# Moving the raw features' share of the top layer from the encoder stage into the interference stage

## The chip, the cores and the metric

The kernel runs on one core of one Trainium2 chip. The metric is the device time of one execution in microseconds (us). The core has five engines that run side by side and meet only at semaphores: TensorE (PE, with its weight loads shown as PEld), VectorE (DVE), ScalarE (ACT), GpSimd (POOL) and SyncE (SP). Here SP and POOL issue the transfers.

## The reference, cut to what matters

A batch of 1024 rows goes through a tower and then a small top network. What the change touches is the join of the two:

```
h  = gelu(layernorm(x @ W1.T + b1) * g + be)          # twice: real and imaginary encoder, 2048 -> 2048
s  = h @ W2.T + b2                                    # 4 tokens of 512, twice
...                                                   # attention over the 4 tokens, output projection
R, I = complex product of each token with int_W       # interference
f[i,j] = cos(phase between token i and token j) * strength
sup    = sum over i, j of f[i,j] * (R, I)[j], divided by its norm
z      = gelu(layernorm(|measure(sup)| @ post_W.T ...))
h = concatenate([z, r_x], axis=1)                     # r_x: the raw features, 1024 x 2048
h = maximum(h @ W_top1 + b_top1, 0)                   # W_top1: 2560 x 512
```

The rows 512 to 2559 of `W_top1` meet only `r_x`, so `r_x @ W_top1[512:]` can be computed anywhere ahead of the head. It is called the top part here: 16 contraction tiles (k) of 128, 4 output tiles of 128, 2 halves of the batch, and three products each, 384 products of 128x512.

## The kernel before, in words

Every large product is made of three matmuls: each factor is split into a high part (ACT rounds it to fp32r) and a rest (DVE subtracts the high part), and hi*hi, lo*hi and hi*lo are accumulated. So each tile that PE reads costs a pass on ACT and one on DVE. The stages run one behind the other: `encoders`, `attention`, `out_proj`, `interference`, `head`.

**Encoders.** The batch is held in SBUF as `src_hi` and `src_lo` (16 k-tiles). Weights stream through a ring of 4. The work is in 17 groups g of 512 outputs; a group is 16 k-steps of 24 matmuls and fills all 8 PSUM banks. ACT evacuates the banks (`evacuate`, L217; with a square too, L213, where statistics are wanted), DVE adds them into `stats` (L294, L299), POOL stores them to `pre`. Groups 0 to 3 are the real encoder's first layer, 4 to 7 the imaginary one's, group 8 (`TOP`) is the top part, 9 to 12 and 13 to 16 are the second layers. The layer norm needs the mean over all 2048 outputs: after group 7 PE multiplies `stats` by a matrix of 1/2048 (L405, eight products), DVE makes mean and variance (L329 to L337), ACT the root, DVE the reciprocal (L341). While PE is in group 8, ACT and DVE turn the stored outputs into h, k-tile by k-tile, over the source that PE has finished with; the second h is made the same way in group 12.

**Interference.** The batch goes in 8 chunks c of 128 rows; each chunk has 4 tokens n, so 32 token tiles of 48 matmuls (L1529 to L1531). The order of each engine is written out by hand in its `chunk(c)`. `load` brings a tile to `stage` (2 slots). `split_hi` (ACT) and `split_lo` (DVE) split it, with the negated imaginary part in `a_hi` and `a_lo` (`split_neg`). PE writes R and I of token n into PSUM banks 2n and 2n+1, so the four tokens have a slot each. `take` (ACT, L1208 and L1209) squares and copies them out, DVE adds the squares (L1341), ACT makes the rough inverse root (`inverse`, L1213 and L1215), DVE refines it (`unit_vector`, L1347 to L1356), multiplies unit vectors pairwise (`pair`, L1375 to L1384) and weighs and sums them (`weigh`, `apply`). PE works in chunk c+1 while DVE is in chunk c. `s_now` (L1432) is DVE's first instruction of each chunk, which marks where one begins. The last part of the stage is the measurement of the first half of the batch: transposes (L1540) and 192 products (L1558 to L1560), whose first full run waits for `split_meas(3)` on DVE (L1366), and whose last result is added by L1504. The head follows.

## Time and profile before

| | |
|---|---|
| device time, median of 3 runs | 3034.54 us (3034.02 to 3035.92) |
| device time of the profiled execution | 3032.8 us |
| span of its profile, first to last instruction | 3031.1 us |
| PE busy | 2837.2 us, 94% |
| DVE busy | 1304.9 us, 43% |
| ACT busy | 1021.4 us, 34% |
| mean granted TensorE clock, as a share of full speed | 0.975 |

The span is 1.7 us shorter than the time of the execution it comes from. Busy shares are means over stages with different limits, so each stage is read by itself. Matmuls are pipelined, so a matmul's duration (0.39) is longer than the distance from one start to the next; distances between starts are used for cost.

### The profile page before, as it was taken

How to read it: one execution, taken by the hardware profiler on the slowest of the kernel's cores; microseconds unless marked ns; L12 is line 12 of the kernel's file. 1: busy time of each engine (PE TensorE's matmuls, PEld its weight loads, DVE VectorE, ACT ScalarE, POOL GpSimd, SP SyncE). 2: the span in 40 equal slices, each digit the busy share in tenths (PEclk: the TensorE clock that was granted, in tenths of full speed). 3: DMA queues.
4: the chain of work that ended last, by engine and by line, in shares of the span. 5: the costliest groups of instructions: out<-in, count | busy, mean ns of one | idle time of the engine just before them, and what ended most of it. 6: DMA issues, size and time to landing. Idle time of an engine off the chain costs nothing. (4 is left out here: it accounts for less than half of the span.)

```text
span 3031.1 us, 38442 instructions
## 1 busy us (share of the span) xinstructions
PE 2837.2 (94%) x14416; PEld 2323.2 (77%) x14416; DVE 1304.9 (43%) x1689; ACT 1021.4 (34%) x1463; POOL 148.8 (5%) x237
## 2 busy tenths in 40 slices
PE   8999999998999999999969999999799898897677
PEld 7888888886888888888858888888677687675565
DVE  4222221225811145111145555555433299998643
ACT  3222221222611144111143443433343454544343
POOL 3300000000100010000010000000000000000000
PEclk9999999999999999999989999999899999999888
DMA  5222211222412243221151111111277311112030
GB/s 178 74 76 76 76 59 62 76 76 76 163 56 75 76 150 113 76 76 59 48 153 56 56 55 55 55 55 42 77 216 227 132 45 53 43 61 76 28 118 14
DMA packets 161835, 253.12 MB, mean 84 GB/s; under 512 B 14946, under 2 KB 80498, under 8 KB 161524
## 3 DMA queue, kind: packets, MB, share of 16 engines
q1 hardware_dynamic: 142932, 191.50, 20.7%
q0 software_dynamic: 18848, 60.91, 5.4%
q8 instruction: 31, 0.51, 0.1%
q14 instruction: 24, 0.20, 0.0%
HBM read 177.91 MB, written 74.45 MB: 83 GB/s over the span
## 5 line engine op out<-in xcount | busy, mean ns | idle before, releaser
L386 PE MATMUL enc_acc<-enc_src_hi,enc_w_hi 128*128 128x512 f32 x2176 | 851.4, 391 | 19.7 <-DVE enc_w_lo L280 12.0
L387 PE MATMUL enc_acc<-enc_src_lo,enc_w_hi 128*128 128x512 f32 x2176 | 849.2, 390 | 0.0
L390 PE MATMUL enc_acc<-enc_src_hi,enc_w_lo 128*128 128x512 f32 x2176 | 671.7, 390 | 0.0
L280 DVE TENSOR_TENSOR enc_w_lo<-enc_w_stage,enc_w_hi 128x512 fp32r<-128x512 f32 x272 | 187.9, 692 | 1033.8 <-ACT enc_w_hi L195 1033.8
L195 ACT ACTIVATE enc_w_hi<-enc_w_stage 128x512 fp32r<-128x512 f32 x272 | 172.3, 634 | 1069.8 <-PE enc_acc L390 1068.9
L386 PEld LDWEIGHTS enc_acc<-enc_src_hi,enc_w_hi 128*128 128x128 f32 x2176 | 409.8, 188 | 112.5 <-issue 9.8
L390 PEld LDWEIGHTS enc_acc<-enc_src_hi,enc_w_lo 128*128 128x128 f32 x2176 | 409.9, 188 | 85.6
L387 PEld LDWEIGHTS enc_acc<-enc_src_lo,enc_w_hi 128*128 128x128 f32 x2176 | 409.9, 188 | 84.2
L1529 PE MATMUL int_ps<-int_w_hi,int_a_hi 128*128 128x512 f32 x512 | 205.2, 401 | 44.3 <-DVE int_a_lo L1361 44.3
L769 PE MATMUL att_ps<-att_s_hi,att_w_hi 128*128 128x512 f32 x512 | 204.2, 399 | 23.5 <-DVE att_w_lo L645 22.8
L1530 PE MATMUL int_ps<-int_w_lo,int_a_hi 128*128 128x512 f32 x512 | 203.1, 397 | 0.0
L1531 PE MATMUL int_ps<-int_w_hi,int_a_lo 128*128 128x512 f32 x512 | 202.4, 395 | 0.0
L770 PE MATMUL att_ps<-att_s_lo,att_w_hi 128*128 128x512 f32 x512 | 200.9, 392 | 0.0
L771 PE MATMUL att_ps<-att_s_hi,att_w_lo 128*128 128x512 f32 x512 | 200.6, 392 | 0.0
L1529 PEld LDWEIGHTS int_ps<-int_w_hi,int_a_hi 128*128 128x128 f32 x512 | 97.5, 190 | 72.5 <-DVE int_a_lo L1361 51.6
L769 PEld LDWEIGHTS att_ps<-att_s_hi,att_w_hi 128*128 128x128 f32 x512 | 97.1, 190 | 47.5 <-issue 23.8
L166 POOL DMA_DIRECT2D pre<-enc_out_stage x136 | 73.5, 542 | 1193.8 <-ACT enc_out_stage L217 1177.4
L981 PE MATMUL out_ps<-out_x_hi,out_w_hi 128*128 128x512 f32 x256 | 101.1, 395 | 24.7 <-DVE out_x_lo L943 24.7
L1531 PEld LDWEIGHTS int_ps<-int_w_hi,int_a_lo 128*128 128x128 f32 x512 | 97.9, 191 | 21.8
L1530 PEld LDWEIGHTS int_ps<-int_w_lo,int_a_hi 128*128 128x128 f32 x512 | 97.9, 191 | 20.8
L771 PEld LDWEIGHTS att_ps<-att_s_hi,att_w_lo 128*128 128x128 f32 x512 | 97.0, 189 | 20.6
L770 PEld LDWEIGHTS att_ps<-att_s_lo,att_w_hi 128*128 128x128 f32 x512 | 97.1, 190 | 19.1
(195 smaller groups left out, 3537.3 us busy)
## 6 DMA issues: line engine op xcount, KB each, us to landing
enc_w_stage<-w_enc SPq DMA_DIRECT2D x272, 256.0 KB, 2.6
pre<-enc_out_stage POOLq DMA_DIRECT2D x136, 256.0 KB, 2.4
enc_src_stage<-pre POOLq DMA_DIRECT2D x32, 512.0 KB, 3.6
att_stage<-pre SPq DMA_DIRECT2D x64, 256.0 KB, 4.4
mixed<-att_out_st SPq DMA_DIRECT2D x32, 512.0 KB, 3.1
out_stage<-mixed SPq DMA_DIRECT2D x128, 128.0 KB, 3.4
attn<-out_out_st SPq DMA_DIRECT2D x16, 1024.0 KB, 4.6
int_stage<-attn SPq DMA_DIRECT2D x32, 512.0 KB, 3.6
```

Source lines behind the costliest of these rows:

```text
L195: act.activation(w_hi[:, k % RING, :], w_stage[:, k % RING, :], ACT.Identity).then_inc(w_hi_done, 1)
L280: dve.tensor_tensor(w_lo[:, k % RING, :], w_stage[:, k % RING, :], w_hi[:, k % RING, :].bitcast(F32), ALU.subtract).then_inc(w_ready, 1)
L386: pe.matmul(acc[:, 2 * mt + h, :], hi, src_hi[:, k, cols], start=k == 0, stop=False)
L387: pe.matmul(acc[:, 2 * mt + h, :], hi, src_lo[:, k, cols], start=False, stop=False)
L390: last = pe.matmul(acc[:, 2 * mt + h, :], lo, src_hi[:, k, cols], start=False, stop=k == KT - 1)
L769: pe.matmul(ps[:, j, :], hi, s_hi[:, e, kt, :], start=kt == 0, stop=False)
L770: pe.matmul(ps[:, j, :], hi, s_lo[:, e, kt, :], start=False, stop=False)
L771: last = pe.matmul(ps[:, j, :], lo, s_hi[:, e, kt, :], start=False, stop=kt == DK - 1)
L981: pe.matmul(ps[:, 4 * r + mt, :], hi, x_hi[:, r, kt, :], start=kt == 0, stop=False)
L1529: pe.matmul(out, hi, wh, start=comp == RE and kt == 0, stop=False)
L1530: pe.matmul(out, hi, wl, start=False, stop=False)
L1531: last = pe.matmul(out, lo, wh, start=False, stop=comp != RE and kt == DK - 1)
```

## The change

1. *Encoders.* Group 8 goes; 16 groups stay, `TURNS = (7, 11)` are now the groups in which an h is made. The means are made one encoder at a time: `means(0)` after group 4, `means(1)` after group 8 (`MEANS = (4, 8)`), four products each; the reciprocal is cut into quarters (`invert`) that stand between weight splits of the next group. POOL stores the split source to DRAM (`top_x`, 32 transfers of 512 KB), loads the 16 weight tiles of the top part, ACT and DVE split them in groups 1 to 4 (`split_top`), and POOL stores both halves (`top_w`, 32 transfers of 256 KB).
2. *Interference.* Ahead of each token tile PE does `top_step`: 12 products of one k-tile into banks 4 to 7, which are held over 16 tiles, one half of the batch in chunks 0 to 3, the other in 4 to 7. Its operands come by `load_top`: two transfers of 512 KB into one buffer `top`, issued by SP once the step before is done (`top_used`). `take_top` empties the four banks in chunks 3 and 7, stages them in two slots of `z` and `unit`, and ACT waits until they are stored. The token tiles share two PSUM slots (banks 0 to 3, `both(n)`), and there is one buffer `neg` for the negated part, which ACT may only write once the tile before is done.
3. *DVE and ACT order in a chunk.* `prod`, `f` and `either` become three slots of `dot`; in `pair` the sum of the flags (`either`) now stands behind the sum f, in the slot that f has read. `add_squares(c, 2)` stands before `pair(c, 0)`; `negate_a` and `split_hi` have new places.
4. Semaphores are merged in `attention`, and the head reads the top part from its own tensor.

```
-    W1_GROUPS, TOP, GROUPS = 8, 8, 17
+    W1_GROUPS, GROUPS = 8, 16
+    TURNS = (7, 11)
+    MEANS = (4, 8)
+    TOP_AT = (4, 7, 10, 13)
...
+            def means(e):
+                pe.wait_ge(summed, 64 * (e + 1))
+                pe.wait_ge(bank_free, 8 * MEANS[e] + 8 + 4)
                 for i in range(2):
                     for h in range(2):
-                        pe.matmul(acc[:, 4 * e + 2 * i + h, :], mean_w[:, :],
+                        pe.matmul(acc[:, 2 * i + h, :], mean_w[:, :], stats[:, e, i, h * HALF:(h + 1) * HALF],
+                                  start=True, stop=True).then_inc(stats_mm, 1)
+                pe.wait_ge(stats_dve, 8 * e + 3)
...
+            def load_top(c, n):
+                if not first(c) or n > 0:
+                    sp.wait_ge(top_used, NT * c + n)
+                half, row = c // 4, (c % 4) * NT + n
+                sp.dma_start(top[:, 0, :, :].bitcast(F32),
+                             scratch["top_x"][row, :, :, half * HALF:(half + 1) * HALF].rearrange("s p b -> p s b")
+                             ).then_inc(top_in, 16)
+                sp.dma_start(top[:, 1, :, :].bitcast(F32), scratch["top_w"][row].rearrange("s p d -> p s d")
+                             ).then_inc(top_in, 16)
...
+            def negate_a(c, n):
                 act.wait_ge(a_split, NT * c + n + 1)
-                act.activation(a_lo[:, n % 2, NEG, :], a_lo[:, n % 2, IM, :].bitcast(F32), ACT.Identity,
+                if not first(c) or n:
+                    act.wait_ge(ready, NT * c + n)
+                act.activation(neg[:, :, :], a[:, n % 2, :, IM, :].bitcast(F32), ACT.Identity,
                                scale=-1.0).then_inc(neg_done, 1)
...
+            def take_top(half):
+                act.wait_ge(top_used, TILES // 2 * (half + 1))
+                for mt in range(DK):
+                    act.activation((z, unit)[mt // 2][:, mt % 2, NT - 1, :], ps[:, 4 + mt, :], ACT.Identity,
+                                   bias=keep["top_bias"][:, mt:mt + 1]).then_inc(top_out, 1)
+                act.wait_ge(top_stored, 32 * (half + 1))
...
+            def top_step(c, n, begin, end):
+                pe.wait_ge(top_in, 32 * (NT * c + n + 1))
+                if begin and not first(c):
+                    pe.wait_ge(top_out, DK)
+                for mt in range(DK):
+                    cols = slice(mt * P, (mt + 1) * P)
+                    hi, lo = top[:, 1, 0, cols], top[:, 1, 1, cols]
+                    pe.matmul(ps[:, 4 + mt, :], hi, top[:, 0, 0, :], start=begin, stop=False)
+                    pe.matmul(ps[:, 4 + mt, :], hi, top[:, 0, 1, :], start=False, stop=False)
+                    step = pe.matmul(ps[:, 4 + mt, :], lo, top[:, 0, 0, :], start=False, stop=end)
+                step.then_inc(top_used, 1)
...
                 for n in range(NT):
-                    R, I = ps[:, 2 * n, :], ps[:, 2 * n + 1, :]
+                    top_step(c, n, isinstance(c, int) and c % 4 == 0 and n == 0,
+                             isinstance(c, int) and c % 4 == 3 and n == 3)
+                    R, I = both(n)[:, 0, :], both(n)[:, 1, :]
```

On ACT, in a middle chunk of the interference, from the inverse root of token 3 to the cosine weight of token 3. Before (the two `int_a_hi` rows are the split of the next tile and its negated part, `int_a_lo` is `split_neg`):

```order
L1213 ACTIVATE int_unit<-int_w 128x512
L1215 ACTIVATE int_unit<-int_unit 128x512
L1235 ACTIVATE int_sup<-int_sup,int_norm 128x1024
L1197 ACTIVATE int_a_hi<-int_stage 128x1024
L1198 ACTIVATE int_a_hi<-int_stage 128x512
L1202 ACTIVATE int_a_lo<-int_a_lo 128x512
L1221 ACTIVATE int_w<-int_f,int_s_now 128x512
```

The same place in the changed kernel, in chunk 3, where `take_top` (L1335) stands in front of `take(3, 3)`; L1323 is `negate_a(4, 0)`, L1317 `split_hi(4, 1)`:

```order
L1349 ACTIVATE int_w<-int_dot,int_s_now 128x512
L1335 ACTIVATE int_z<-int_ps,keep_top_bias 128x512 x2
L1335 ACTIVATE int_unit<-int_ps,keep_top_bias 128x512 x2
L1329 ACTIVATE int_unit<-int_ps 128x2x512
L1330 ACTIVATE int_z<-int_ps 128x2x512
L1341 ACTIVATE int_unit<-int_w 128x512
L1343 ACTIVATE int_unit<-int_unit 128x512
L1323 ACTIVATE int_neg<-int_a 128x1024
L1317 ACTIVATE int_a<-int_stage 128x1024
L1363 ACTIVATE int_sup<-int_sup,int_norm 128x1024
L1349 ACTIVATE int_w<-int_dot,int_s_now 128x512
```

The negation has moved in between the inverse root and the next tile's split, and is now one instruction of 1024 elements. In the other chunks the L1335 rows are missing and the rest is the same.

On DVE, one `pair` of the interference, before (the flags are added between the products and their sum):

```order
L1375 TENSOR_TENSOR int_prod<-int_unit 128x1024
L1377 TENSOR_TENSOR int_either<-int_is_zero 128x512
L1381 TENSOR_TENSOR int_f<-int_prod 128x512
L1384 TENSOR_TENSOR int_f<-int_f,int_either 128x512
```

And in the changed kernel, with `add_squares(c, 2)` (L1467) in front of the first pair of a chunk:

```order
L1467 SCALAR_TENSOR_TENSOR int_w<-int_unit 128x512
L1508 TENSOR_TENSOR int_dot<-int_unit 128x1024
L1511 TENSOR_TENSOR int_dot<-int_dot 128x512
L1514 TENSOR_TENSOR int_dot<-int_is_zero 128x512
L1516 TENSOR_TENSOR int_dot<-int_dot 128x512
```

Each of the four now follows one whose result it needs, or whose input it overwrites.

## Rows read from the trace of the kernel before

**Rows 1.** The page: busy us, share and instructions of each engine.

```profile
PE 2837.2 (94%) x14416; PEld 2323.2 (77%) x14416; DVE 1304.9 (43%) x1689; ACT 1021.4 (34%) x1463; POOL 148.8 (5%) x237
```

**Rows 2.** Windows of the encoders: length, busy us of each engine, granted clock, DMA share.

```profile
715.30:736.40 21.10, 9.91 (x17) 4.06 (x17) 14.34 (x19) 7.45 (x11) 3.22 (x6) 0.78 0.23 92
736.40:762.00 25.60, 23.42 (x86) 18.72 (x87) 21.31 (x12) 8.01 (x9) 2.45 (x5) 0.84 0.29 103
762.00:1523.00 761.00, 761.00 (x3359) 630.20 (x3358) 200.64 (x229) 195.31 (x274) 49.05 (x92) 1.00 0.27 88
```

**Rows 3.** Timeline of PE, group 7 to 8: start, us, what.

```profile
714.62 0.61 PE L390 MATMUL enc_acc<-enc_src_hi,enc_w_lo 128*128 128x512 f32 x2
721.71 9.89 PE L405 MATMUL enc_acc<-enc_stats,enc_mean_w 128*128 128x512 f32 x16 [6.47 <-DVE enc_stats L299]
736.39 0.80 PE L386 MATMUL enc_acc<-enc_src_hi,enc_w_hi 128*128 128x512 f32 x1 [4.78 <-DVE enc_stats L334]
...
757.29 0.50 PE L386 MATMUL enc_acc<-enc_src_hi,enc_w_hi 128*128 128x512 f32 x1 [2.18 <-DVE enc_w_lo L280]
```

**Rows 4.** Timeline of ACT at the end of group 7.

```profile
711.06 0.69 ACT L213 ACTIVATE enc_square<-enc_acc,enc_group_bias 128x512 f32<-128x512 f32 x1 [0.49 <-PE enc_acc L390]
711.64 0.68 ACT L217 ACTIVATE enc_out_stage<-enc_acc,enc_group_bias 128x512 f32<-128x512 f32 x1
```

**Rows 5.** Timeline of DVE after group 7.

```profile
728.21 1.23 DVE L329 COPY enc_stats<-enc_acc 128x1024 f32<-128x1024 f32 x1 [6.55 <-PE enc_acc L405]
```

**Rows 6.** Windows of two interference chunks, cut where DVE begins them.

```profile
2429.80:2481.00 51.20, 51.20 (x224) 41.91 (x224) 49.30 (x66) 25.99 (x35) 0.00 (x0) 1.00 0.13 43
...
2636.90:2688.80 51.90, 46.33 (x192) 36.99 (x191) 49.56 (x68) 25.86 (x37) 0.00 (x0) 0.96 0.16 50
```

**Rows 7.** Timeline of DVE in a middle chunk.

```profile
2584.92 0.17 DVE L1432 TENSOR_SCALAR int_s_now<-keep_strength 128x16 f32 x1
...
2603.36 2.19 DVE L1396 SCALAR_TENSOR_TENSOR int_w<-int_f,int_s_now,int_w 128x512 f32<-128x512 f32 x3
...
2636.88 0.17 DVE L1432 TENSOR_SCALAR int_s_now<-keep_strength 128x16 f32 x1
...
2640.09 1.23 DVE L1375 TENSOR_TENSOR int_prod<-int_unit 128x1024 f32<-128x1024 f32 x1
2641.23 0.42 DVE L1377 TENSOR_TENSOR int_either<-int_is_zero 128x512 bf16<-128x512 bf16 x1
2641.57 0.69 DVE L1381 TENSOR_TENSOR int_f<-int_prod 128x512 f32<-128x512 f32 x1
2642.29 0.69 DVE L1384 TENSOR_TENSOR int_f<-int_f,int_either 128x512 f32<-128x512 f32 x1
2642.90 0.68 DVE L1341 SCALAR_TENSOR_TENSOR int_w<-int_unit 128x512 f32<-128x512 f32 x1
...
2644.94 0.69 DVE L1350 TENSOR_TENSOR int_w<-int_w,int_unit 128x512 f32<-128x512 f32 x1 [0.90 <-ACT int_unit L1215]
```

**Rows 8.** Timeline of ACT in the same chunk.

```profile
2629.27 1.04 ACT L1197 ACTIVATE int_a_hi<-int_stage 128x1024 fp32r<-128x1024 f32 x1
...
2643.61 0.63 ACT L1213 ACTIVATE int_unit<-int_w 128x512 f32<-128x512 f32 x1 [5.46 <-DVE int_w L1341]
```

**Rows 9.** Timeline of PE, first product of the interference stage.

```profile
2392.84 0.80 PE L1529 MATMUL int_ps<-int_w_hi,int_a_hi 128*128 128x512 f32 x1 [12.07 <-DVE int_a_lo L1361]
```

**Rows 10.** Timeline of DVE, end of the interference stage.

```profile
2740.81 0.17 DVE L1432 TENSOR_SCALAR int_s_now<-keep_strength 128x16 f32<-128x16 f32 x1
...
2803.89 0.16 DVE L1432 TENSOR_SCALAR int_s_now<-keep_strength 128x16 f32<-128x16 f32 x1
...
2832.10 1.22 DVE L1366 TENSOR_TENSOR int_w_lo<-int_stage,int_w_hi 128x1024 fp32r<-128x1024 f32 x1
...
2876.73 0.69 DVE L1504 TENSOR_TENSOR int_amp<-int_amp,int_im_sq 128x512 f32<-128x512 f32 x1 [10.19 <-ACT int_amp L1260]
```

**Rows 11.** DMA issues: size of each, us from issue to landing.

```profile
attn<-out_out_st SPq DMA_DIRECT2D x16, 1024.0 KB, 4.6
```

More of the change, by code:

```diff
@@ new lines, in store_x @@
+            def store_x(k):
+                for part, tile in enumerate((src_hi, src_lo)):
+                    pool.dma_start(scratch["top_x"][k, part], tile[:, k, :].bitcast(F32)).then_inc(x_stored, 16)
+            pool.wait_ge(src_ready, KT)
+            for g in range(MEANS[0]):
+                store(g)
+                load_top(4 * g)
+                load_top(4 * g + 1)
+                for k in range(4 * g, 4 * g + 4):
+                    store_x(k)
+                store_top(4 * g)
+                load_top(4 * g + 2)
+                store_top(4 * g + 1)
+                load_top(4 * g + 3)
+                store_top(4 * g + 2)
+                store_top(4 * g + 3)
@@ L188, in _ @@
+            for i in range(2):
+                pool.wait_ge(top_stored[i], 16 * KT)
+            pool.wait_ge(x_stored, 32 * KT)
         @block.scalar
@@ new lines, in _ @@
+            for e, turn in enumerate(TURNS):
+                read_means(e)
+                if e == 0:
+                    add_stats(MEANS[0], 1, range(4, 8))
+                g = MEANS[e] + 1
+                for k in range(EARLY, KT):
+                    split_w(g, k)
+                    if 6 <= k < 10:
+                        invert(e, k - 6)
+                for k in range(EARLY):
+                    split_w(g + 1, k)
+                if e == 0:
+                    add_stats(g, 1)
+                g = MEANS[e] + 2
+                group(g, False)
+                if e == 0:
+                    add_stats(g, 1)
+                g = turn
@@ L1270, in chunk @@
-                if not first(c):
                     norm_inverse(c - 1)
-                if exists(c, 0):
-                    split_hi(*ahead(c, 0))
+                begin_weights(c, 1)
+                if isinstance(c, int) and c % 4 == 3:
+                    take_top(c // 4)
                 take(c, 3)
-                if exists(c, 0):
-                    split_neg(*ahead(c, 0))
-                if last:
-                    x_part(IM)
-                begin_weights(c, 1)
-                inverse(c, 3)
+                inverse(c, 3)
@@ L1281, in chunk @@
+                if not last(c):
+                    negate_a(c + 1, 0)
+                    split_hi(c + 1, 1)
+                else:
+                    for t in range(M_TILES):
+                        split_meas(t)
+                    x_part(RE)
                 if not first(c):
                     scale_sup(c - 1)
-                if last:
+                begin_weights(c, 3)
+                if last(c):
+                    x_part(IM)
                     split_meas(2)
+                    split_meas(3)
@@ L1311, in _ @@
                 act.activation(w3_hi[:, t, :, :], stage[:, t % 2, :, :], ACT.Identity).then_inc(hi_done, 1)
-            for n in range(2):
-                split_hi(0, n + 2)
-                split_neg(0, n + 2)
-                take(0, n)
-                inverse(0, n)
-            split_hi(1, 0)
-            split_neg(1, 0)
+            split_hi(0, 2)
+            take(0, 0)
+            negate_a(0, 1)
+            inverse(0, 0)
+            take(0, 1)
+            inverse(0, 1)
+            negate_a(0, 2)
+            split_hi(0, 3)
             chunk(0)
-            with act.Fori(1, CHUNKS - 2) as c:
+            with act.Fori(1, 3) as c:
                 chunk(c)
-            chunk(CHUNKS - 2)
-            split_meas(0)
-            split_meas(1)
-            x_part(RE)
+            chunk(3)
+            with act.Fori(4, CHUNKS - 1) as c:
+                chunk(c)
             chunk(CHUNKS - 1)
@@ L1451, in chunk @@
                 weigh(c, 1)
+                add_squares(c, 3)
                 weigh(c, 2)
-                if last:
-                    split_meas(2)
+                if not first(c):
+                    norm_refine(c - 1)
+                if not last(c):
+                    split_lo(c + 1, 1)
+                else:
+                    split_meas(0)
+                    split_meas(1)
                 unit_vector(c, 3)
-                if exists(c, 1):
-                    split_lo(*ahead(c, 1))
-                if last:
-                    split_meas(3)
+                if last(c):
+                    x_rest(RE)
                 pair(c, 3)
@@ L1486, in _ @@
             dve.wait_ge(quarter_set, 3)
-            for n in range(2):
-                split_lo(0, n + 2)
-                add_squares(0, n)
+            split_lo(0, 2)
+            add_squares(0, 0)
             unit_vector(0, 0)
-            split_lo(1, 0)
+            add_squares(0, 1)
+            split_lo(0, 3)
             chunk(0)
-            with dve.Fori(1, CHUNKS - 2) as c:
+            with dve.Fori(1, CHUNKS - 1) as c:
                 chunk(c)
-            chunk(CHUNKS - 2)
-            split_meas(0)
-            split_meas(1)
-            x_rest(RE)
             chunk(CHUNKS - 1)
```

470 lines of the change are left out of this document (269 added, 201 removed).

## The prediction

> **What bounds the kernel now.** I read the page first: PE is busy 94% of the span [rows 1], so a change of the order of work pays only where PE stands or runs at the low clock. Two places matter. In the encoders the windows show PE without a gap at the full clock from 762 to 1523: 3359 products in 761 us, 0.2266 us each [rows 2], so a group of 384 is 87.0 us. Between groups 7 and 8 it stands: the last product of group 7 starts at 714.85 and the first of group 8 at 736.39 [rows 3]. In the interference the first chunks are PE's (51.2 us busy of 51.2), the later ones are not: 192 products need 43.5 us, the chunk lasts 51.9 [rows 6]. DVE is what it waits for: its chunk begins at 2584.92 and the next at 2636.88, 51.96 us, with one wait of 0.90 in it [rows 7]. So PE has some 8 us to spare in each later chunk, and 12 products ahead of each tile (4 x 12 x 0.2266 = 10.9 us a chunk) fill that and go 2.4 us beyond it: PE's floor becomes 240 x 0.2266 = 54.4 us.
>
> **Encoders: what goes.** Group 8: 87.0 us. The stall for both means: 736.39 - 715.2 = 21.2. The half-rate stretches after it: the window behind it has a mean clock of 0.84 in 25.6 us, that is 8.2 us at 1.2 GHz instead of 2.4, in which half the products are lost: 4.1. In the same window PE waits 2.2 for a weight split [rows 3], since the two reciprocals hold DVE; they are now cut into quarters between splits. Together 114.5 us.
>
> **Encoders: what comes.** *means(0)*, after group 4. Its banks 0 to 3 are free when ACT has done eight evacuations: they begin at 711.06, 4.1 ahead of the group's end, and step by 0.57 [rows 4], so 0.5 after the end. Eight products took 9.9 us, some of it at the low clock (mean 0.78) [rows 2, 3]; four at the full clock are between 2.5 and 4.9, I take 3.6, and DVE can copy after two, 1.8. Copy, square and subtraction are 1.26 each (1.23 and a hand-over) [rows 5], 3.8. PE goes on 0.5 + 1.8 + 3.8 = 6.1, say 6.2 after the end. Each group with squares costs PE 1.2 anyway (16 evacuations x 0.57 = 9.1 end 5.1 after the end, the eighth pair of banks is wanted after 4.1), and this pause contains it: 5.1 net. Behind `means(0)` on DVE stand four banks' sums, which hold the squares of banks 6 and 7 on ACT until about 9.8; PE wants them at 6.2 + 4.1 = 10.3. *means(1)*, after group 8, has no squares ahead: 5.6. Group 7's evacuation is no longer inside a stall: 1.1. The clock: in the old kernel a stand of 2.2 us at 757 was followed by products at the low clock, and the two restarts cost 2.0 each (half of 4.1). I charge 1.8 for each of the two pauses: 3.6. Sum 15.4 (bounds 10 and 20). Encoders: -114.5 + 15.4 = **-99**.
>
> On the clock the Trainium skill, "TensorE: Matmul & The Clock Gate", HAM oscillation, has the clock fall after PE has stood for a whole idle window, so that a pause as short as these would keep it. The row at 757.29 speaks against it. By the page the encoders' gain would be 103 instead of 99.
>
> The transfers and splits of the top part are hidden in groups 1 to 4. ACT is held in front of `split_top` until POOL's load has landed, but a weight split is wanted only one ring turn later (4 x 5.44 us), and DVE is busy about a quarter of the time in such a stretch (201 of 761 us [rows 2]). If that cover failed it would cost some us in each of four groups.
>
> **Interference, steady chunk.** DVE's own work: 51.96 - 0.90 (the squares of token 2 are now added ahead of a pair, so the root is ready) = 51.06. `pair` is 2.81 from start to start [rows 7], with the flags in the shadow of the product. In the new order the chain is product 1.26, sum 0.72, flags 0.45, sum 0.61 = 3.04: +0.23, six times, +1.4. So 52.4. Two waits on ACT come on top. (a) After `add_squares(c, 3)` ACT does the root 0.67 + 0.63, then `negate_a(c+1, 0)` 0.95 (1024 elements as the 1.04 of [rows 8], less the overlap) and `split_hi(c+1, 1)` 1.04, 3.4 with hand-overs; DVE has only `weigh(c, 2)` (two of the three in 2.19 [rows 7]) and the norm between, 1.8: wait 1.6. (b) After `add_squares(c+1, 1)` the same chain of 3.4 stands against `apply(c, 3)`, two of 1.2: wait 1.0. Sum 55.0; counted through instruction by instruction, with the overlaps of the rows, 54.7. I take 54.8.
>
> PE is coupled to this by one buffer and two slots. Measured from DVE's chunk start: `negate_a(c+1, 2)` is done at 52.6, PE needs it 36 products (8.2) into tile 2. From there PE runs 2.7, then 13.6 a tile; it comes to the same point 54.4 later, 0.4 ahead of need. So PE, DVE and ACT close within half a us of each other, and the chunk is 54.8 with PE at 99%. Tile 3 ends at 14.2 in the next chunk, ACT takes it at 14.9.
>
> **Chunks 3 and 7.** Behind `take_top` on ACT wait `take(c, 3)`, the root, the negation, the split, and through them DVE. Four evacuations 2.3 us, then 1 MB to DRAM, which takes 4.6 to land [rows 11], 7.4 with issue; DVE had 1.8 to spare: **+5.6** in chunk 3.
>
> **Start.** The first product was at 2392.84 [rows 9]; now 1 MB of `top` is queued behind the first tiles, 2 us more. `load_top(0, 1)` stands on SP behind the four weight tiles and the tiles 2 and 3: PE waits about 4 more. Two slots instead of four mean that DVE's chunk 0 starts near 2434 and meets PE late: with 7 tiles x 13.6 from the first product, chunk 1 begins at about 2494.5, where it was 2481.0 [rows 6]: +13.5.
>
> **End.** Before, from the start of chunk 6 (2740.8) to that of chunk 7 (2803.9) were 63.1 us, and 72.8 to the last sum at 2876.7; its last 43.4 us are the products that start when DVE has `split_meas(3)` done at 2833.3 [rows 10]. Now chunk 7 starts straight after chunk 6, but PE ends its last tile 14.2 into it, and `take_top` (with 2 MB of `sup` loads queued behind its stores, 9 us) pushes `add_squares(7, 3)` to 25.1. Then on DVE: weigh 1.4, norm 0.4, two meas splits to 30.5, unit vector 3.1, `x_rest(RE)` 2.2, two pairs 6.1, weigh 0.8, a split 1.2, apply 1.2, `x_rest(IM)` 2.2, the last split 1.2: 48.4. The end is at 48.4 + 43.1 = 91.5 after the start of chunk 7.
>
> Chunk 1 to the end: 6 x 54.8 + 5.6 + 91.5 = 425.9, ending at 2494.5 + 425.9 = 2920.4 against 2876.7: **+43.7**. The head is as before. Total: -99 + 44 = -55. The profiled execution's 3032.8 becomes 2977.8; the median of the runs is 1.7 above it, so **2979.5**.
>
> **The rivals.**
>
> *A. Everything closes better.* The chunk is PE's 54.4, the clock does not fall after the short pauses (-3.6), the start costs half (-6). For it: the sums of DVE leave 2 us. Time about 2967. Chance 0.15.
>
> *B. The three-way coupling is looser.* Each wait on ACT moves DVE, DVE moves `take`, `take` moves PE; where two waits fall one behind the other rather than side by side, both are paid. Those of (a) and (b) again, 2.6, would make the chunk 57.4: 7 x 2.6 = 18, and 2998. For it: PE has 0.4 of slack. Against it: each wait was placed by rows. Chance 0.2.
>
> *C. Single buffer exposed, slower than before.* `top` is one buffer: its load starts only when a step is done and has one tile, 48 x 0.2266 = 10.9 us. If the pair of transfers takes L to land, a chunk is 4 x (L + 2.7). This passes 54.8 at L = 11.0, and the change loses when it gains back 55 over 8 chunks, 61.7 a chunk: L = 12.7. The 4.6 of 1 MB [rows 11] speak against it; for it, SP issues these loads in one queue with the tile loads and the `sup` store, each behind a wait. At L = 13 the time is 3045. Chance 0.04. The Trainium skill (its first page, Best Practices) wants buffers doubled so that transfers overlap with compute, which a single `top` goes against.
>
> *D. The encoders give less.* Groups 1 to 4 stand on the top part's splits, or the means' pauses are near the old 10 each: +10 to +15, 2992. Chance 0.11.
>
> **How the numbers follow.** The forecast has 0.5, A 0.15, B 0.2, C 0.04, D 0.11. The forecast's own bounds: encoders +5 and -5, chunk 0.7 each way (5), start and end 4 each: some 9 together. The range from 2963 to 3000 takes in most of A, B and D. 0.2% is 6 us, about what a measurement can tell from no change: faster above that 0.94, same 0.02, slower 0.04.
>
> **What the profile will show.** PE's pause after group 4 and after group 8 near 6 us each and no wait in groups 1 to 4; DVE's chunk starts 54.8 apart, PE 99% busy in them at full clock, with waits on `negate_a` of tile 2; one chunk 5 to 6 longer; from chunk 7 to the last sum about 91 us. The prediction is wrong if PE waits for `top` itself, if the chunks are over 56, or if PE's clock falls inside them.

## The result and the profile after

The changed kernel takes 2984.51 us, median of four runs from 2981.22 to 2985.83, against 3034.41 of the kernel before, also of four runs. The ratio is 0.9833, interval 0.9816 to 0.985. A second set, taken with the first experiments, gave 2981.81 (2979.74 to 2984.3). The forecast was 2979.5 with a range from 2963 to 3000. The profiled execution is the fastest of its set (2981.22, span 2979.6), so its own gain is 51.6 us against the 55 of the sum; the medians are 49.9 apart.

The page of the changed kernel, the row that answers to [rows 1]: PE has the same number of products, in a shorter span.

```profile
PE 2826.5 (95%) x14416; PEld 2319.6 (78%) x14416; DVE 1313.5 (44%) x1695; ACT 1022.6 (34%) x1432; POOL 187.7 (6%) x309
```

**Encoders.** First the timeline of PE around the two means slots (start, us, what, idle time before and its releaser), and then ACT's first evacuation of groups 4, 5, 8 and 9. They answer to [rows 3] and [rows 4].

```profile
453.29 3.67 PE L490 MATMUL enc_acc<-enc_stats,enc_mean_w 128*128 128x512 f32 x8 [0.70 <-ACT enc_out_stage L262]
459.54 0.79 PE L474 MATMUL enc_acc<-enc_src_hi,enc_w_hi 128*128 128x512 f32 x1 [2.58 <-DVE enc_stats L400]
...
818.58 0.49 PE L474 MATMUL enc_acc<-enc_src_hi,enc_w_hi 128*128 128x512 f32 x1 [2.58 <-DVE enc_stats L400]
```

```profile
448.99 0.68 ACT L262 ACTIVATE enc_out_stage<-enc_acc,enc_group_bias 128x512 f32<-128x512 f32 x1
...
544.84 0.69 ACT L262 ACTIVATE enc_out_stage<-enc_acc,enc_group_bias 128x512 f32<-128x512 f32 x1
...
808.34 2.00 ACT L262 ACTIVATE enc_out_stage<-enc_acc,enc_group_bias 128x512 f32<-128x512 f32 x3 [0.45 <-ACT enc_group_bias L251]
...
901.71 1.97 ACT L262 ACTIVATE enc_out_stage<-enc_acc,enc_group_bias 128x512 f32<-128x512 f32 x3 [0.48 <-PE enc_acc L478]
```

The distance between such rows is what a group costs. From group 4 to 5 it is 95.85 us, from 8 to 9 93.37; groups without a slot are 88.04 apart with squares and 87.04 without. So the slots cost 7.8 and 6.3, together 14.1. The duration of one product shows what differs: the first after the slot took 0.79 in one place, the low clock, and 0.49 in the other. One product is not proof, since the clock can fall a moment after a restart; the windows behind the two restarts, with the granted clock in the third number from the end, settle it:

```profile
459.60:466.00 6.40, 6.40 (x22) 5.16 (x23) 5.18 (x10) 5.34 (x7) 1.08 (x2) 0.74 0.21 82
818.60:825.00 6.40, 6.40 (x28) 5.33 (x29) 0.95 (x2) 2.17 (x3) 0.00 (x0) 1.00 0.15 44
```

**Interference.** The windows of the stage's start, of a steady chunk, of chunk 3 and of chunk 7 to the last sum, as in [rows 6]:

```profile
2296.80:2338.30 41.50, 38.17 (x149) 30.93 (x150) 12.84 (x14) 15.64 (x18) 0.00 (x0) 0.89 0.42 136
2398.70:2453.60 54.90, 54.90 (x242) 45.13 (x242) 50.67 (x68) 25.80 (x32) 0.00 (x0) 1.00 0.40 125
2508.50:2569.20 60.70, 56.22 (x245) 45.34 (x244) 50.82 (x68) 27.86 (x36) 0.00 (x0) 1.00 0.41 130
2734.00:2827.00 93.00, 67.47 (x289) 55.25 (x287) 54.15 (x71) 33.24 (x41) 0.00 (x0) 0.87 0.22 77
```

DVE's timeline, its chunk starts and its waits, which answers to [rows 7, 10]:

```profile
2398.66 0.17 DVE L1563 TENSOR_SCALAR int_s_now<-keep_strength 128x16 f32 x1
2453.61 0.17 DVE L1563 TENSOR_SCALAR int_s_now<-keep_strength 128x16 f32 x1
2508.55 0.17 DVE L1563 TENSOR_SCALAR int_s_now<-keep_strength 128x16 f32 x1
...
2532.08 0.69 DVE L1467 SCALAR_TENSOR_TENSOR int_w<-int_unit 128x512 f32<-128x512 f32 x1 [5.63 <-ACT int_unit L1329]
...
2569.23 0.17 DVE L1563 TENSOR_SCALAR int_s_now<-keep_strength 128x16 f32 x1
...
2645.94 1.23 DVE L1490 TENSOR_TENSOR int_a<-int_stage,int_a 128x1024 fp32r<-128x1024 f32 x1 [1.62 <-ACT int_a L1317]
2677.97 1.22 DVE L1490 TENSOR_TENSOR int_a<-int_stage,int_a 128x1024 fp32r<-128x1024 f32 x1 [0.78 <-ACT int_a L1317]
...
2734.05 0.17 DVE L1563 TENSOR_SCALAR int_s_now<-keep_strength 128x16 f32<-128x16 f32 x1
...
2826.55 0.69 DVE L1636 TENSOR_TENSOR int_amp<-int_amp,int_im_sq 128x512 f32<-128x512 f32 x1 [10.18 <-ACT int_amp L1389]
```

A steady chunk is 54.95 and 54.94 us, chunk 3 is 60.68. The two waits stand where the forecast had them: 1.62 for 1.6 and 0.78 for 1.0. PE's own timeline has its wait at the second top step, and ACT's the one behind the store of the top rows:

```profile
2316.74 0.80 PE L1653 MATMUL int_ps<-int_top 128*128 128x512 f32 x1 [3.27 <-DMA int_top<-top_w]
```

```profile
2524.63 1.26 ACT L1335 ACTIVATE int_unit<-int_ps,keep_top_bias 128x512 f32<-128x512 f32 x2
2531.02 1.03 ACT L1329 ACTIVATE int_unit<-int_ps 128x1024 f32<-128x1024 f32 x1 [5.13 <-DMA top<-int_unit]
```

### The profile page after: what moved, and what is told of

It reads as the page before. It is cut to its first block and busy times, and to the rows that moved or that the text cites. A ratio compares the mean times of both kernels' runs of the same rounds, so it can differ in the third digit from the quotient of the medians.

```text
span 2979.6 us, 37949 instructions
## 1 busy us (share of the span) xinstructions
PE 2826.5 (95%) x14416; PEld 2319.6 (78%) x14416; DVE 1313.5 (44%) x1695; ACT 1022.6 (34%) x1432; POOL 187.7 (6%) x309
## 5 line engine op out<-in xcount | busy, mean ns | idle before, releaser
L474 PE MATMUL enc_acc<-enc_src_hi,enc_w_hi 128*128 128x512 f32 x2048 | 800.5, 391 | 18.8 <-DVE enc_w_lo L339 10.7
L475 PE MATMUL enc_acc<-enc_src_lo,enc_w_hi 128*128 128x512 f32 x2048 | 798.4, 390 | 0.0
L478 PE MATMUL enc_acc<-enc_src_hi,enc_w_lo 128*128 128x512 f32 x2048 | 631.8, 390 | 0.0
L478 PEld LDWEIGHTS enc_acc<-enc_src_hi,enc_w_lo 128*128 128x128 f32 x2048 | 385.2, 188 | 80.4
L475 PEld LDWEIGHTS enc_acc<-enc_src_lo,enc_w_hi 128*128 128x128 f32 x2048 | 385.4, 188 | 79.2
L1678 PE MATMUL int_ps<-int_w_hi,int_a 128*128 128x512 f32 x384 | 150.3, 391 | 0.0
L1680 PE MATMUL int_ps<-int_w_hi,int_a 128*128 128x512 f32 x384 | 150.1, 391 | 0.0
L1679 PE MATMUL int_ps<-int_w_lo,int_a 128*128 128x512 f32 x384 | 150.1, 391 | 0.0
L872 PE MATMUL att_ps<-att_w_hi,att_s_hi 128*128 128x512 f32 x256 | 101.4, 396 | 0.0
L1071 PE MATMUL out_ps<-out_x_lo,out_w_hi 128*128 128x512 f32 x256 | 100.4, 392 | 0.0
L1072 PE MATMUL out_ps<-out_x_hi,out_w_lo 128*128 128x512 f32 x256 | 100.2, 391 | 0.0
```

The source lines that it names most:

```text
L474: pe.matmul(acc[:, 2 * mt + h, :], hi, src_hi[:, k, cols], start=k == 0, stop=False)
L475: pe.matmul(acc[:, 2 * mt + h, :], hi, src_lo[:, k, cols], start=False, stop=False)
L478: last = pe.matmul(acc[:, 2 * mt + h, :], lo, src_hi[:, k, cols], start=False, stop=k == KT - 1)
L872: pe.matmul(ps[:, v % 4, :], hi, w_hi[:, VR + e, kt, :], start=kt == 0, stop=False)
L1678: pe.matmul(out, hi, wh, start=comp == RE and kt == 0, stop=False)
L1679: pe.matmul(out, hi, wl, start=False, stop=False)
```

## The experiments

All edits are against the changed kernel. Their rows are read as above.

**First: take the top rows early.** `take_top` stood directly ahead of `take(c, 3)` and ended with the wait for its store.

```diff
                 if not first(c):
                     norm_squares(c - 1)
+                if isinstance(c, int) and c % 4 == 3:
+                    act.wait_ge(norm_sum, c)
+                    take_top(c // 4)        # without its last wait
+                if not first(c):
                     norm_inverse(c - 1)
                 begin_weights(c, 1)
                 if isinstance(c, int) and c % 4 == 3:
-                    take_top(c // 4)
+                    act.wait_ge(top_stored, 32 * (c // 4 + 1))
                 take(c, 3)
```

> ScalarE's take of the top rows in chunks 3 and 7 is issued ahead of norm_inverse and of the begin of weight piece 1, and its wait for the store of those rows stands alone where the whole stood before. Theory (the stall is the distance from the issue of that store to its landing, with nothing else between): VectorE's wait of 5.6 us in chunk 3 falls to under 1 us, chunk 3 goes from 60.7 to 55 to 56.5 us, TensorE's wait of 1.97 us at chunk 4's first top step goes, and chunk 7's wait shrinks too; total 5 to 10 us less than the changed kernel. Rival (the 5.7 us in chunk 3 is a longer store that would only be met later, or other work absorbs it): total within 2 us of the changed kernel.

Measured: 2972.20 us (2971.27 to 2975.42, 4 runs), ratio to before 0.9798 [0.9782, 0.9814], 9.6 under the changed kernel on the same chip (2981.81). ACT's timeline shows the last rows taken 11.6 us after DVE's chunk 3 began, where it was 16.1, and the wait cut from 5.13 to 2.68; DVE's chunk 3 lasts 55.90.

```profile
2519.95 1.27 ACT L1335 ACTIVATE int_unit<-int_ps,keep_top_bias 128x512 f32<-128x512 f32 x2
...
2526.03 1.03 ACT L1329 ACTIVATE int_unit<-int_ps 128x1024 f32<-128x1024 f32 x1 [2.68 <-DMA top<-int_unit]
```

```profile
2508.33 0.17 DVE L1566 TENSOR_SCALAR int_s_now<-keep_strength 128x16 f32 x1
...
2564.23 0.17 DVE L1566 TENSOR_SCALAR int_s_now<-keep_strength 128x16 f32 x1
```

DVE's own wait there falls from 5.63 to 0.86. From DVE's chunk 7 (2728.97) to the last sum (2815.35) it is 86.4 us. Against the changed kernel's profile of the same set (chunk 3 60.52, end 91.1, from the run again below) the edit gains 4.6 and 4.8, together 9.4 of the 9.6; against the first profile (60.68 and 92.5) it would be 4.8 and 6.1. So the stall had been paid in full in both chunks. The theory holds and its rival falls.

**Second: split ahead of the negation.** Both places of the ACT loop:

```diff
-                    negate_a(c + 1, 0)
                     split_hi(c + 1, 1)
+                    negate_a(c + 1, 0)
...
-                    negate_a(c + 1, 2)
                     split_hi(c + 1, 3)
+                    negate_a(c + 1, 2)
```

> ScalarE splits the next tile's high half before it negates the previous one, at both places of a chunk. Theory (a steady chunk is VectorE's own 52.4 us and its two waits on ScalarE's split, 1.6 and 0.8 to 1.0 us, with TensorE's products just under it at 54.4): both waits fall under 0.8 us, VectorE would need about 53.2, and the chunk stops at TensorE's floor of 54.4 instead of 54.94; total about 3 us less over six chunks. Rival (TensorE already sets the chunk, and VectorE's waits are only its slack): the chunk stays at 54.9 and VectorE's idle time moves to another wait, such as one on TensorE; total unchanged within 1 us.

Measured: 2983.18 us (2979.32 to 2984.6), no difference that can be measured. DVE's timeline in a steady chunk, which lasts 54.81:

```profile
2674.89 0.17 DVE L1563 TENSOR_SCALAR int_s_now<-keep_strength 128x16 f32 x1
2679.68 0.69 DVE L1467 SCALAR_TENSOR_TENSOR int_w<-int_unit 128x512 f32<-128x512 f32 x1 [1.61 <-ACT int_unit L1329]
...
2697.41 1.23 DVE L1490 TENSOR_TENSOR int_a<-int_stage,int_a 128x1024 fp32r<-128x1024 f32 x1 [0.67 <-ACT int_a L1317]
...
2729.70 0.17 DVE L1563 TENSOR_SCALAR int_s_now<-keep_strength 128x16 f32<-128x16 f32 x1
```

One wait is gone and the other went from 1.62 to 0.67, but a new one of 1.61 has come, on ACT's copy of a finished product, and in the trace ACT waits there for PE. PE shows no wait at all in the chunk. So PE now sets the chunk, at 54.81 and not at the 54.4 of the forecast; each reading was half right. The chunk behind the store, which PE enters with work in hand, lasts 53.87: that is DVE's own work, 53.87 - 0.68 - 0.66 = 52.5, the same as 54.94 - 1.62 - 0.78 = 52.5 in the changed kernel, where the forecast had 52.4. The edit also shortens chunk 0, from 60.37 to 58.47, and the last stretch, from DVE's chunk 7 to the last sum, is 93.3 us where the two profiles of the changed kernel have 92.5 and 91.1; the eleventh experiment comes back to this.

**Third: the second top step's load ahead of token tile 3.**

```diff
-            for n in (2, 3):
-                sp.wait_ge(w_split, n + 1)
-                load(0, n)
+            sp.wait_ge(w_split, 3)
+            load(0, 2)
             load_top(0, 1)
+            sp.wait_ge(w_split, 4)
+            load(0, 3)
```

> SyncE issues the transfer of the top step for tile 1 ahead of the load of token tile 3 and not behind it. Theory (the 3.27 us that TensorE waits at the second top step are that transfer's late issue, and this wait pushes all of interference): that wait goes to under 1 us and chunk 1 begins 2 to 3.3 us earlier; total 2 to 3 us less. Rival (VectorE's first tiles or token tile 3 set when chunk 1 begins): TensorE's wait reappears one or two tiles later and the total is within 1 us of the changed kernel.

Measured: 2977.95 us (2975.79 to 2980.5), 3.9 under the changed kernel's median; the two intervals overlap (0.9795 to 0.9827, and 0.981 to 0.9843), so the trace has to carry it. PE waits 1.31 in place of 3.27, and DVE's chunk 1 begins 97.34 us after the stage's first product (2397.12 - 2299.78), before the edit 101.80 (2398.66 - 2296.86). That is 4.5 us (4.2 against the second profile of the changed kernel), more than the 2.0 by which the wait shrank: the restart at the second top step was at the low clock before (0.80 a product) and is not here, where the granted clock is 1.00 from 2303.4 to 2325. The profiled execution is the slowest of its set (2980.50) all the same: in its encoders the clock fell behind both slots, as told below.

```profile
2316.64 0.50 PE L1654 MATMUL int_ps<-int_top 128*128 128x512 f32 x1 [1.31 <-DMA int_top<-top_w]
```

**The changed kernel again**, as the measure for these three.

> The changed kernel itself, as the measure for the three others on the same chip: 2979 to 2986 us, steady chunks 54.9 us, chunk 3 60.7 us.

Measured: 2981.81 us, chunks 54.92, chunk 3 60.52. What it adds is the clock. Here the restart after group 4 was at full clock (0.49 a product) and the one after group 8 at the low one (0.77): the group distances are 94.29 and 95.01 where the first profile had 95.85 and 93.37. The low clock costs 1.6 and came once in each of these two executions, not at the same place. Over all twelve traces that have both slots it came once in nine; in three (the third, seventh and tenth experiments) it came in both places, with group distances of 95.9 and 94.9, and behind group 4 it fell only one or two products after the restart.

**Fourth: fewer products in each top step.** Eight of twelve are left out, so the top rows lack their low parts.

```diff
-                    pe.matmul(ps[:, 4 + mt, :], hi, top[:, 0, 0, :], start=begin, stop=False)
-                    pe.matmul(ps[:, 4 + mt, :], hi, top[:, 0, 1, :], start=False, stop=False)
-                    step = pe.matmul(ps[:, 4 + mt, :], lo, top[:, 0, 0, :], start=False, stop=end)
+                    step = pe.matmul(ps[:, 4 + mt, :], hi, top[:, 0, 0, :], start=begin, stop=end)
```

> Each top step makes one product for each of its four outputs instead of three (the high by high one); the two others are left out, so TensorE has 8 x 4 = 32 products fewer in a chunk and the rows of the top layer lack the low parts. Nothing else changes. Theory (the changed kernel's steady chunk of 54.94 us is VectorE's own work with its two waits on ScalarE, and TensorE's 54.8 lies just under it): the chunk stays at 54.7 to 54.95 us though TensorE has 7.3 us less to do, and VectorE's waits stay near 0.8 and 1.6. Rival (TensorE holds the chunk): it falls by more than 0.5 us.

Measured, one run: 2979.60 us. A single time says little here, since runs of one kernel lie up to 5 us apart, so the distances in the trace are read. The last two steady chunks, 5 and 6, are 54.91, with the waits 0.77 and 1.61 in their old places, though PE makes 32 products fewer in each. Chunks 1, 2 and 4 are 56.35, 55.47 and 55.45, outside the expected 54.7 to 54.95; PE now waits for the negated tile, 2.31 and 3.28 us in the rows around chunk 1, and the granted clock is 0.95 over that chunk. No chunk is shorter by more than 0.03 us, so the rival falls. In the changed kernel DVE with its waits on ACT sets the steady chunk, as forecast.

**Fifth: both together.** The same top rows as in the fourth.

> The two edits together: ScalarE splits before it negates, and each top step makes 4 products instead of 12 (the rows of the top layer lack the low parts). With TensorE out of the way and the waits on ScalarE shortened, VectorE is left alone. Theory: the chunk is its own work and the 0.67 us that each wait was seen to keep, 52.4 + 1.35 = 53.8 to 53.9 us, as in the one chunk behind the store in the second experiment (53.87). Rival (the other 0.9 us between 54.8 and 53.9 are not TensorE's): 54.8.

Measured, one run: 2981.58 us, chunks from 55.46 to 56.41. Neither expectation came: with less to do on PE the chunks are longer. PE's and DVE's timelines and a window of PE's restart:

```profile
2621.25 0.80 PE L1676 MATMUL int_ps<-int_w_hi,int_neg 128*128 128x512 f32 x1 [4.24 <-ACT int_neg L1323]
```

```profile
2627.83 0.69 DVE L1467 SCALAR_TENSOR_TENSOR int_w<-int_unit 128x512 f32<-128x512 f32 x1 [3.15 <-ACT int_unit L1329]
```

```profile
2621.00:2628.00 7.00, 6.75 (x17) 5.36 (x18) 3.70 (x7) 1.42 (x3) 0.00 (x0) 0.54 0.24 75
```

PE runs ahead, stands 4.24 us for the negated tile, which the swap has made 1 us later, and comes back at a granted clock of 0.54. Its twelve remaining products of the tile then step by 0.43 us, so the tile ends late, ACT copies it late, and DVE waits 3.15. Where the clock stayed low for less of the time (0.76 from 2565.8 to 2572.8) the chunk is 55.46 and not 56.35. This is the loop that the forecast called its rival B: PE, ACT and DVE waiting for each other one after the other. It appears once PE has room to stop. In the changed kernel PE has none, and its top products keep it going at full clock.

**Sixth: the address of token 3's weights**, with the second experiment's edit. The reason for 54.81: the 48 products of token tile 3 follow each other more slowly than all others, in the kernel before too.

```diff
-        norm = m.sb("norm", [P, 4])
+        norm = m.sb("norm", [P, 16])
```

> ScalarE splits before it negates, as in the second experiment, and the small tile of norms ahead of token tile 3's weights in SBUF is 64 bytes wide and not 16, which moves those weights by 48 bytes. In every run so far the 48 products of token tile 3 follow each other at 0.234 us where all others do at 0.2267, 0.37 us a chunk. Theory A (the address of these weights does it): they go at 0.2267 and the chunk, which TensorE sets in this kernel, falls from 54.81 to 54.4 us. Theory B (it is something else about that time, such as the transfers or the engines that then work): 54.8 as before.

Measured, one run: 2978.37 us, chunks of 54.73 to 54.75, tile 3's products 0.2334 apart where they were at 0.2343. Theory A falls for this shift of 48 bytes: most of the excess over 0.2267 stays.

**Seventh: twice the transfers in front of each top step.** The added two copy the weights to a spare place in DRAM; PE waits for them too.

```diff
+                for again in range(2):
+                    sp.dma_start(scratch["spare"][again].rearrange("s p d -> p s d"),
+                                 scratch["top_w"][row].rearrange("s p d -> p s d")).then_inc(top_in, 16)
...
-                pe.wait_ge(top_in, 32 * (NT * c + n + 1))
+                pe.wait_ge(top_in, 64 * (NT * c + n + 1))
```

> Two more transfers of 512 KB, from the top weights in DRAM to an unused place in DRAM, are issued behind each top step's own two and counted with them, so that a step's operands are ready only when 2 MB have moved and not 1. Theory (the single buffer has room: a step's transfers land about 5.7 us after their issue where 10.9 are to be had): the landing goes to 8 to 12 us; up to 10.9 the steady chunk stays within 0.3 us of 54.9, and if it comes to exceed that, the chunk is 4 x (landing + 2.7). Rival (the buffer is already near its limit, or the queue behind it carries the tile loads late): the chunk grows by more than 2 us even with a landing under 10.9.

Measured, one run: 2995.88 us. SyncE's timeline shows the four issues of a step, and the page what the added ones take to land (last number, us):

```profile
2642.17 0.36 SPq L1224 DMA_DIRECT2D int_top<-top_x  x1
2642.57 0.47 SPq L1227 DMA_DIRECT2D int_top<-top_w  x1
2643.09 1.20 SPq L1230 DMA_DIRECT2D spare<-top_w  x2
```

```profile
spare<-top_w SPq DMA_DIRECT2D x64, 512.0 KB, 6.7
```

From the first issue to the last landing it is about 8.2 us (0.9 to the first added issue, 0.6 to the second, 6.7 to its landing), for 5.7 in the changed kernel (0.4 and the 5.3 of the second transfer), of the 10.9 that a tile gives. The steady chunks stay at 54.92 and chunk 3 at 60.69. The loss lies ahead of chunk 1: DVE's chunk 0 begins 10.1 later (2348.40) and chunk 1 13.7 later (2412.31). Of this 2.9 came before the stage (the last product of `out_proj` starts at 2285.86 and not 2282.98), 1.6 of them by the clock behind both slots. The other 10.8 are the stage's start, where PE waits 17.21 and 6.89 for these transfers. Chunk 1 is 0.7 longer. A single buffer is enough in the loop; in the start the landing is paid.

**Eighth: the edits together** (early take, start, swap, wider tile of norms).

> The edits of the first, second, third and sixth experiment together: ScalarE takes the top rows early, splits before it negates, SyncE issues the second top step's transfers ahead of token tile 3's load, and the tile of norms is 64 bytes wide. Theory (they act at different places and add): the changed kernel's median less 9.6 for the early take, 3.9 for the start and up to 2 for the order of split and negation: 2966 to 2970 us, ratio to the kernel before about 0.978. Rival (two of them feed on the same slack, as the split ahead of the negation makes the negation 1 us later for TensorE): 2971 us or more, with TensorE waiting for the negated tile.

Measured: 2966.29 us (2964.63 to 2967.86, 5 runs), ratio to before 0.9773 [0.976, 0.9786], 16 to 18 us under the two medians of the changed kernel. PE's wait at the second top step is 0.98, chunk 3 55.81, a steady chunk 54.74. The gains lie in the start and in chunks 3 and 7. They are not a plain sum: the last stretch, chunk 7 to the last sum, is 89.8 us, where the early take alone had 86.4.

**Ninth: no products in the means slots.** The mean and the variance are left wrong in value.

```diff
-                pe.wait_ge(summed, 64 * (e + 1))
-                pe.wait_ge(bank_free, 8 * MEANS[e] + 8 + 4)
-                ... four products ...
-                pe.wait_ge(stats_dve, 8 * e + 3)
+                pe.sem_inc(stats_mm, 4)
...
-                both = lambda i: acc[:, 2 * i:2 * i + 2, :].rearrange("p h n -> p (h n)")
+                dve.wait_ge(summed, 64 * (e + 1))
+                both = lambda i: stats[:, e, i, :]
```

> The four products of each means slot and TensorE's waits around them are left out; VectorE reads its own sums where it read the products, so the mean and the variance are wrong in value and all the other work is done. Theory (the two pauses after groups 4 and 8 are what the slots cost, 5.1 and 5.6 us, and the granted clock does not fall in them): the encoders' last product comes 10 to 12 us earlier than in the changed kernel, where it starts 1427.07 after the span's start. Rival (the evacuation of group 4's banks or the sums behind it hold TensorE anyway): 5 us or less.

Measured, one run: the encoders' last row begins at 1419.61, in the changed kernel at 1427.52 (one product behind the 1427.07 of the expectation): 7.9 us, between the two expectations. This execution's first product is 1.0 later, so the work itself is shorter by more; by the group distances it is 2.3 + 6.3 = 8.6. The distance from group 8 to 9 is 87.07, so that slot gives back its whole 6.3. From group 4 to 5 it is 93.56: PE stands there all the same, and for longer at the low clock.

```profile
460.59 0.79 PE L475 MATMUL enc_acc<-enc_src_hi,enc_w_hi 128*128 128x512 f32 x1 [3.20 <-ACT enc_out_stage L262]
```

```profile
460.50:467.20 6.70, 6.61 (x16) 4.76 (x17) 4.25 (x7) 4.62 (x7) 1.08 (x2) 0.54 0.27 94
```

```profile
459.27 0.69 ACT L258 ACTIVATE enc_square<-enc_acc,enc_group_bias 128x512 f32<-128x512 f32 x1 [3.12 <-DVE enc_stats L358]
```

What holds PE is the evacuation of banks 6 and 7, whose squares wait for DVE's sums (the last row), and these stand behind `read_means`. The forecast had that chain 0.5 us ahead of need. So `means(0)` and `read_means` share one pause, and removing one leaves the other.

**Tenth: token 2's weights in token tile 3's products**, on top of the second kernel; token 3's features are wrong in value.

```diff
-                return w3_hi[:, part * 2 + kt // 2, kt % 2, :], w3_lo[:, part * 2 + kt // 2, kt % 2, :]
+                t = 8 + part * 2 + kt // 2
+                return int_w["hi"][:, t, kt % 2, :], int_w["lo"][:, t, kt % 2, :]
```

> On top of the second experiment's kernel (split ahead of the negation), TensorE reads token 2's weights in token tile 3's products, so that token 3's features are wrong in value and every other instruction is the same. The question is why the 48 products of token tile 3 follow each other at 0.234 us and not 0.2267. Theory A (it is where token 3's weights lie in SBUF): tile 3 runs at 0.2267 and the chunk goes from 54.81 to 54.4 us, TensorE's floor as it was forecast. Theory B (it is the time in the chunk, such as transfers or the other engines' work beside it): 0.234 and 54.8 stay.

Measured, one run: chunks of 54.39 to 54.42. PE's timelines, first product of tile 3 and first of the top step behind it, in the second kernel and then in this one:

```profile
2681.14 0.40 PE L1678 MATMUL int_ps<-int_w_hi,int_a 128*128 128x512 f32 x1
...
2692.38 0.39 PE L1653 MATMUL int_ps<-int_top 128*128 128x512 f32 x1
```

```profile
2682.85 0.39 PE L1679 MATMUL int_ps<-int_w_hi,int_a 128*128 128x512 f32 x1
...
2693.73 0.39 PE L1654 MATMUL int_ps<-int_top 128*128 128x512 f32 x1
```

48 products take 11.24 us with `w3_hi` and `w3_lo`, and 10.88 with the other buffers, at the same point of the chunk. So it is the buffers, not the time. Why they are slower is open: a shift of 48 bytes changed little, a move of the same weights to another region of SBUF was not tried, and this experiment changes the values that are read along with their place.

**Eleventh: early take and start alone.**

> The first and the third experiment's edits together, without the swap of split and negation and without the wider tile of norms: what the eighth kernel holds less those two. Theory (the swap gives 0.2 us in each steady chunk and costs more at the end, where the eighth kernel takes 89.8 us from VectorE's chunk 7 to the last sum and the first one 86.4): chunks 54.92 us, end 86.4 us, total 1 to 3 us under the eighth kernel's 2966.3, 2963.5 to 2965.5. Rival (the early start moves the end by itself, and the swap is no part of it): end 89 us or more, total 2967 to 2969.

Measured: 2967.40 us (2966.12 to 2969.58, 5 runs), ratio 0.9784 [0.9771, 0.9797]. The kernel is not faster than the eighth, and not measurably slower, so my forecast of the total fell. The end is 87.3 us, nearer the theory's 86.4 than the rival's 89: the swap does lengthen the end. What the theory missed is what the swap gains ahead of it. From DVE's chunk 0 to its chunk 7 the eighth kernel takes 387.2 us and this one 390.9, of which 1.9 is chunk 0 (58.45 against 60.36); the second experiment shows the same, 392.0 against 395.6. The gain of 3.7 and the loss of 2.5 at the end leave nothing that the medians can tell. Why the end grows is open. The granted clock does not explain it: it is 0.86 from the take to the last sum in both (the first experiment has 0.88).

## Why the prediction came out

**Encoders, -99 forecast.** The last products begin at 1427.52 instead of 1525.63, 98.1 earlier, in a kernel whose first product was 0.9 later: -99.0. The old crossing, 114.07 from the first evacuation of group 7 to that of group 8, less 87.04, is 27.0; the forecast had 21.2 + 4.1 + 2.2 = 27.5. The slots are 14.1 against 5.1 + 5.6 + 3.6 = 14.3. Of this the clock was 1.6 where 3.6 was charged, and the pauses 12.5 where they were put at 10.7; the two misses cancel, which is luck. PE has no wait inside groups 1 to 4, so rival D did not happen.

By the rule of the Trainium skill, "TensorE: Matmul & The Clock Gate", HAM oscillation, pauses as short as these keep the clock. Nine of the twelve traces agree for one slot and not for the other, where a stand of 2.58 us was followed by a window at 0.74; three agree for neither. The clock cost 1.6 in the nine and 3.1 in the three, so my charge of 3.6 was too high and the page's nothing too low. The row at 757.29, which the forecast leaned on, does not show the fall by its 0.50; the window from 757.3 to 762 of that trace does, with a granted clock of 0.64.

**Interference, +43.7 forecast.** Set against the end of out_proj, which moved by -97.4, the last sum moved by -50.2: +47.2. The terms:

- Start: DVE's chunk 1 lies 15.1 later (2398.66 against 2480.98, -82.3), forecast 13.5. Miss 1.6. PE's wait for the second step was 3.3, forecast about 4; the low clock behind it was not in the sum, and the third experiment got 4.5 us back there, some of it by that clock.
- Six steady chunks: 54.94, forecast 54.8. The cause was right: DVE's 52.5 and two waits, shown by the fourth experiment. PE's floor was wrong. It is 54.8 and not 54.4, as the tenth experiment shows, because one tile in four reads slower buffers. PE had less room than I said, by 0.4; that cost nothing here, since DVE was just above it, but it is what ate the second experiment's gain.
- Chunk 3: +5.74 over a steady one, forecast 5.6, shown by the first experiment.
- Chunk 7 to the last sum: 92.5, forecast 91.5. Inside it two misses cancel. The squares of token 3 are added 22.3 us into the chunk (2756.34) and not at 25.1: ACT's wait for the store is 4.94, as in chunk 3, and the `sup` loads behind it added nothing. But DVE then waits 2.76 for ACT in `x_rest(RE)` (L1559), which the sum did not have. So `split_meas(3)` is done at 48.4, just as forecast, and the last products take 44.1 where the sum had 43.1. The row it was read from [rows 10] gives 43.4. The rows, DVE's timeline of the changed kernel, with `split_meas(3)` last:

```profile
2756.34 0.69 DVE L1467 SCALAR_TENSOR_TENSOR int_w<-int_unit 128x512 f32<-128x512 f32 x1 [5.36 <-ACT int_unit L1329]
...
2767.43 2.29 DVE L1559 TENSOR_TENSOR int_w_lo<-int_ps,int_w_hi 128x2048 fp32r<-128x2048 f32 x1 [2.76 <-ACT int_w_hi L1372]
...
2781.18 1.22 DVE L1495 TENSOR_TENSOR int_w_lo<-int_stage,int_w_hi 128x1024 fp32r<-128x1024 f32 x1
```

Together 1.6 + 1.0 (all chunks) + 1.0 = 3.6 us. With 0.9 from the later first product, 0.7 between the encoders and out_proj's end, and 1.3 gained in the head, the sum of 55.3 comes down to 51.4, and the profiled execution gained 51.6. The medians gained 49.9. One more low stretch in the encoders would be worth 1.6 of that difference, but no trace of the other executions shows it. Single us are within what runs differ by: the same encoders ended at 1426.4 to 1429.4 in the traces.

**Rivals.** A (all closes better) did not come; its 54.4 was a floor that this kernel does not have. B (a looser coupling) did not come in this kernel but did in the fifth experiment. C: landing 5.7 of 10.9; with 8.2 the chunk still does not move. The Trainium skill, "Trainium Kernel Development and Optimization", Best Practices, advises doubled buffers so that transfers overlap with compute; in this loop going without them showed no cost.

## What to carry to other kernels

Read the cost of a stall as the distance between equal events of neighbouring rounds, not from the idle times alone: it holds the clock and the hidden part. When a long stage is balanced to within a us between three engines, taking work from one may make it slower: here PE, once it had room to stop, came back at the low clock. Remove the waits at the edges (the first loads, the one store that an engine sits out) before shortening the loop. A wait for a store belongs as late as its buffer is next written, with the work that produces the store as early as its input allows.

## What the runs showed of the hardware

- The same 128x512 products on the same instructions step by 0.2267 us from one SBUF buffer and 0.2343 from another, 3.4% apart; the kernel before, the changed one and its variants all have it in token tile 3, and only the tenth experiment, which reads other buffers there, has not.
- The length of a stand alone did not decide whether the clock fell. Behind the same stand of 2.58 us at the means slot of group 8, the granted clock of the next 6.4 us was 1.00 in the first profile and 0.73 in the second.
- The first product of a restart does not tell whether the clock fell. At the second top step of the second profile a stand of 4.08 us was followed by a product of 0.50 us, and the granted clock was 1.00 for the first 0.8 us and 0.50 from then on, to 2321.2 at least:

```profile
2317.40:2318.20 0.80, 0.74 (x3) 0.65 (x4) 0.00 (x0) 0.80 (x1) 0.00 (x0) 1.00 0.87 233
2318.20:2321.20 3.00, 3.00 (x8) 2.32 (x8) 1.22 (x2) 1.67 (x3) 0.00 (x0) 0.50 0.24 85
```

- A program's low-clock restarts can move between executions and leave the time equal: after group 4 in one, after group 8 in another, 1.6 us each. In three of twelve traces both came.
